# A graph network on one core: bias by a drawn diagonal, and five dense groups under way

**Trace summary.** One profiled execution on the slowest core, in us unless ns is written; L12 is line 12 of the kernel. 1 busy time (PEld: TensorE's weight loads), 2 busy tenths in 40 slices (PEclk: granted clock), 3 DMA queues, 4 the chain that ended last, 5 costly groups with the idle time before them and its releaser, 6 DMA issues. The chain is left out here.

```text
span 4822.5 us, 70778 instructions
## 1 busy us (share of the span) xinstructions
PE 4018.8 (83%) x21307; PEld 2747.4 (57%) x21307; DVE 3738.7 (78%) x9183; ACT 2856.9 (59%) x7332; POOL 2642.5 (55%) x2517
## 2 busy tenths in 40 slices
PE   2999987888888699988766776899999999988876
PEld 1677764566655466665544444677766666644433
DVE  4556657988866689976689989887778888867776
ACT  0677754655565466665546666787755555544444
POOL 1777777887677233357625544544342232237776
PEclk9999987999999799999977888999999999988898
DMA  1555533765533268843336655566644444333322
GB/s 44 152 153 159 151 106 91 157 170 162 155 87 92 62 189 216 215 129 87 87 106 177 175 164 156 155 179 174 172 116 119 116 116 117 110 92 86 87 87 62
DMA packets 746079, 630.68 MB, mean 131 GB/s; under 512 B 76107, under 2 KB 612003, under 8 KB 745702
## 3 DMA queue, kind: packets, MB, share of 16 engines
q1 hardware_dynamic: 682982, 523.82, 38.0%
q0 software_dynamic: 62720, 102.33, 8.6%
HBM read 362.39 MB, written 265.06 MB: 130 GB/s over the span
## 5 line engine op out<-in xcount | busy, mean ns | idle before, releaser
L1216 POOL DMA_INDIRECT edge_rows<-dram_normed_rows,list_last x588 | 588.0, 1000 | 784.4 <-PE banks L1224 524.7
L723 PE MATMUL banks<-centre,line_turned 128*128 128x128 f32 x3136 | 462.2, 295 | 134.2 <-POOL line_turned L801 86.8
L723 PEld LDWEIGHTS banks<-centre,line_turned 128*128 128x128 f32 x3136 | 417.7, 206 | 232.3 <-POOL line_turned L801 122.9
L806 DVE TENSOR_REDUCE line_sums<-line_elu 128x4 f32<-128x512 f32 x588 | 396.6, 678 | 156.5 <-ACT line_elu L745 143.1
L757 ACT ACTIVATE line_elu<-banks,gat_bias 128x512 f32<-128x512 f32 x588 | 399.0, 681 | 188.6 <-PE banks L690 185.2
L670 PEld LDWEIGHTS banks<-line_roots,bias_picks 128*128 128x128 f32 x3136 | 416.8, 203 | 145.7 <-ACT line_roots L738 100.8
L670 PE MATMUL banks<-line_roots,bias_picks 128*128 128x128 f32 x3136 | 450.0, 290 | 48.1 <-ACT line_roots L738 47.7
L801 POOL TENSOR_TENSOR line_turned<-line_turned,line_elu 128x512 f32<-128x512 f32 x196 | 261.4, 1334 | 406.0 <-DVE line_elu L817 388.1
L690 PE MATMUL banks<-line_elu,gat_weights 128*128 128x512 f32 x784 | 430.0, 635 | 35.2 <-DVE line_elu L817 30.1
L1216 POOL DMA_INDIRECT edge_rows<-dram_gat_rows,list_last x392 | 379.8, 969 | 135.1 <-issue 118.7
L795 DVE TENSOR_SCALAR line_elu<-line_elu 128x512 f32<-128x512 f32 x588 | 303.5, 520 | 187.6 <-ACT line_elu L757 182.5
(11 more groups left out here) (308 smaller groups left out, 10040.8 us busy)
## 6 DMA issues: line engine op xcount, KB each, us to landing
edge_rows<-dram_normed_rows SPq DMA_DIRECT2D x245, 256.0 KB, 4.1
dram_gat_rows<-gat_rows SPq DMA_DIRECT2D x196, 264.0 KB, 3.3
line_rows<-in_x SPq DMA_DIRECT2D x196, 256.0 KB
dram_normed_rows<-edge_rows SPq DMA_DIRECT2D x196, 256.0 KB
out<-line_turned SPq DMA_DIRECT2D x195, 256.0 KB, 2.6
gat_state<-dram_gat_state SPq DMA_DIRECT2D x147, 256.0 KB, 4.0
dram_gat_state<-x_turned SPq DMA_DIRECT2D x98, 256.0 KB
dram_gat_state<-gat_state SPq DMA_DIRECT2D x98, 256.0 KB
```

The costliest lines, as they stand in the source:

```text
L723: last = self.nc.tensor.matmul(self.bank(k)[:, self.tile(j)], self.XT[:, k, self.tile(j)], self.w.centre[:, :], start=True, stop=True)
L806: self.nc.vector.tensor_reduce(self.raw[:, k, n, :], tiles_of(self.E[:, k, :]), AX.X, ALU.add).then_inc(self.reduced[n], 1)
L1216: nc.gpsimd.indirect_dma_start(dst[:, j, :], None, table, bass.IndirectOffsetOnAxis(ap=index[:, c * T + j:c * T + j + 1], axis=0)).then_in ...
```

**Starting point.**

| what | us |
|---|---|
| median of 3 runs | 4835.12 |
| the profiled execution | 4824.25 |
| span of its records | 4822.5 |
| TensorE busy | 4018.8 (83%) |
| VectorE busy | 3738.7 (78%) |
| ScalarE busy | 2856.9 (59%) |
| GpSimd busy | 2642.5 (55%) |

**Computes.**

```python
x = _layernorm(x + _L0_gnn_ref(x, edge_index, L0_gnn_W, L0_gnn_att_src, L0_gnn_att_dst, L0_gnn_bias), axis=-1)  # 3 GAT layers, ELU
x = _layernorm(x + _L1_gnn_ref(x, src, dst, L1_gnn_W, L1_gnn_b), axis=-1)            # own row and mean of the neighbours
x = _layernorm(x + _L2_gnn_ref(x, L2_gnn_weight, L2_gnn_self_loop_weight, L2_gnn_bias, edge_index, edge_type_8, 100000), axis=-1)
x = _layernorm(x + _L3_gnn_ref(x, src, dst, L3_gnn_Wq, ...), axis=-1)                # attention over the edges
# a node without an edge gets, from each layer, only what depends on its own row
```

**Modification.** The roots are no longer transposed and spread by a table. A diagonal matrix is drawn in the group's own buffer for each of the four tiles (identity times a root per partition), and one product of a bias matrix with all 512 columns adds the scaled bias. ScalarE draws it with four 128x128 copies; from group 133 on GpSimd draws it with one product of 128x512. The sums of the squares go into the group's own bank, so that no bank is shared and five groups are under way. A group has 11 steps on TensorE, before 13. ELU is kept as ELU + 1, and the biases are corrected for it. In the last GAT sums ScalarE takes relu and exp where VectorE took the bound. The two passes behind GAT hold three chunks where they held two, and the relation pass has its own rows in a second family of steps. All lists of steps are new; dense groups per stage, counted in TensorE's lists:

| stage | before | after |
|---|---|---|
| first rows | 38.2 | 38.6 |
| softmax of layer 0 | 6.2 | 6.0 |
| GAT sums 0 | 25.4 | 27.3 |
| gather 1 | 22.2 | 23.5 |
| softmax of layer 1 | 3.7 | 3.5 |
| GAT sums 1 | 19.0 | 20.6 |
| gather 2 | 22.3 | 27.4 |
| softmax of layer 2 | 4.0 | 3.6 |
| GAT sums 2 | 19.4 | 20.3 |
| mean of the neighbours | 19.6 | 23.7 |
| relations | 15.8 | 1.4 |

```diff
-LANES = 4
-SHARED = 4
+LANES = 5
...
+SCALAR_ELU = range(0, 0)
+POOL_DIAGONALS = (range(133, 196),)
+def pool_draws(b):
+    return any(b in groups for groups in POOL_DIAGONALS)
...
-    def tensor_flip(self, pe, b, n):
-        pe.wait_ge(self.rooted[n], self.rooted.at(n, b))
-        self.wait_shared(pe, b, n)
-        self.nc.tensor.transpose(self.roots(), self.root[:, b % LANES, n, :], self.w.ident[:, :]).then_inc(self.flipped[n], 1)
-
     def tensor_bias(self, pe, b, n):
         k = b % LANES
-        pe.wait_ge(self.flip_kept[n], self.flip_kept.at(n, b))
-        for j in range(T):
-            last = self.nc.tensor.matmul(self.bank(k)[:, self.tile(j)], self.w.picks[:, n, j, :], self.w.rootT[:, k, :],
-                                         start=False, stop=j == T - 1)
-        last.then_inc(self.biased[n], 1)
+        drew = self.pool_drew if pool_draws(b) else self.act_drew
+        pe.wait_ge(drew[n], drew.at(n, self.turn[b]))
+        self.nc.tensor.matmul(self.bank(k), self.w.spread_bias[:, n, :], self.E[:, k, :], start=False, stop=True
+                              ).then_inc(self.biased[n], 1)
...
-    def scalar_flipped(self, act, b, n):
-        act.wait_ge(self.flipped[n], self.flipped.at(n, b))
-        self.nc.scalar.activation(self.w.rootT[0:T, b % LANES, :], self.roots(), ACT.Copy).then_inc(self.flip_kept[n], 1)
+    def scalar_diagonal(self, act, b, n):
+
+        k = b % LANES
+        act.wait_ge(self.rooted[n], self.rooted.at(n, b))
+        for j in range(T):
+            last = self.nc.scalar.activation(self.E[:, k, self.tile(j)], self.w.ident[:, :], ACT.Copy,
+                                             scale=self.root[:, k, n, j:j + 1])
+        last.then_inc(self.act_drew[n], 1)
...
-        self.nc.gpsimd.tensor_tensor(self.XT[:, k, :], self.XT[:, k, :], self.E[:, k, :], ALU.add).then_inc(self.joined[0], 1)
+        nc.gpsimd.tensor_tensor(self.XT[:, k, :], self.XT[:, k, :], self.E[:, k, :], ALU.add).then_inc(self.joined[0], 1)
+        if pool_draws(b):
+            for n in range(2):
+                yield
+                pool.wait_ge(self.rooted[n], self.rooted.at(n, b))
+                nc.gpsimd.tensor_tensor(tiles_of(self.E[:, k, :]), w.ident[:, :].unsqueeze(1).broadcast_to([P, T, D]),
+                                        self.root[:, k, n, :].unsqueeze(2).broadcast_to([P, T, D]), ALU.mult
+                                        ).then_inc(self.pool_drew[n], 1)
...
+            if final:
+                nc.scalar.activation(side(s, i), summed_rows, ACT.Relu, bias=w.last_bias[:, 0:1], scale=-1.0
+                                     ).then_inc(exped[0], 1)
...
+        def bound(s):
+            act.wait_ge(exped[0], exped.at(0, c, s))
+            nc.scalar.activation(side(s, i), side(s, i), ACT.Exp, scale=-1.0).then_inc(lowered[0], 1)
```

More of the change, by code:

```diff
@@ L154 @@
+            "efiifghhiighiiggjjgikhgkjhjkkhijjhkkhilhliiljkililljmmkjlkjmmjkjmlkjmnknklnnloolmnlnoloppoomppnmqqpp"
+            "momnqqmm",
     },
@@ L197 @@
+            "aArtrA",
     },
@@ new lines @@
+            "pJsroJKopqKKoKpoqKLprLLsLpqLAqrApAApqqABqstBBraBBCrtCCrCbsCDaDrDDsrtDEsbsEEEctEFsFsFFtsaFGstbGGtGacG"
+            "HtdHHtHabaHIdtIIaItbaIJabJJcJadJKeaKbKKcdKLbeLLbLfcLAcAAbAdbcABcdBBBceBCcfgCCcCdeCDdfgDDdDefDEehEdEE"
+            "dEFheFFfFgifFGeeGGfGegGHefhHHfgHigfHIfjIIIgIJgjkgJJJghJKgikKKKhjhKLlhLLLiLAhjlAAAhhABhikBBjlBijmBCCi"
+            "CCkiCDiliDDiDjkDEjklEEjEmnEFlFFjFkjlFGklGGkGlmGHnokHHkHlmHInoIIlIpmIJmJJJnJKmpKKoKnKLmnnLLLmmLAmnoAA"
+            "nApnAn",
+        "scalar":
+            "kljAjAjkmjkllnkknllmnAkABlABmABCBBCBklmmCDCCDCklmnoDkDEDkEDlomEpEFElFEmpnFmFGFmGFnoqGGHGqGHnonpqrHnH"
+            "IHrHIonopqInIJrIoJInoprJnJKoJpKJqsppoKoKLKqLKoprsqqLoALLAqLrpApABAqABpqrprstBCBqBCBqrtsaCDCDCaCbsrtD"
+            "rsDEDrEDrstsbEFEEFsEctaFtFGFsGFstbtacGsGHGsHGtabdHaHIHdIHaatbItIJaIJtItbcdJKJJKaJbcbdeKaKLKaLKabecLA"
+            "LLAcLfdbcAcABbABcAbdeBbBCBfCBcgdedCcCDCfDCcdgefDcEDDEDedEhEFEdEFdefdeghFfFGFeGFfifgGGHGeGHefgheiHeHI"
+            "fHIgHfjggIfIJIfgJIjhJkJKJgKJghijkKghKLKgLKhihLlLALhALjlAABAhABihjikhlBhCBBCiBijkCimCDClDCijjkDiDEDiE"
+            "DijklmEFEEFlEnkkjlFlFGFjGFjklmGjGHGnGHkomHkHIHkIHklnomIJIJIlImnpJlJKJlKJmomnpKnKLKmLKnnLLALmLAmnompA"
+            "mAnAnA",
@@ L293 @@
+            "AAmnAopn",
     },
@@ L576, in bias_rows @@
                      stop=False)
-MEANS = 2
-TENSOR_STEPS = 13
-SHARED_STEPS = {6: 0, 9: MEANS, 10: 1}
-def shared_uses():
-    uses, steps = [], {}
-    for stage in ORDER:
-        for letter in stage.get("tensor", ""):
-            if letter.islower():
-                group, step = steps.get(letter, (ord(letter) - ord("a"), 0))
-                if step in SHARED_STEPS:
-                    uses.append((group, SHARED_STEPS[step]))
-                steps[letter] = (group, step + 1) if step + 1 < TENSOR_STEPS else (group + LETTERS, 0)
-    return uses
+SCALAR_ELU = range(0, 0)
+POOL_DIAGONALS = (range(133, 196),)
+def pool_draws(b):
+    return any(b in groups for groups in POOL_DIAGONALS)
 class DenseLine:
@@ L616, in __init__ @@
         self.turned, self.taken, self.joined, self.kept, self.relued = (sig.make(1) for _ in range(5))
-        self.layered, self.exped, self.lowered, self.elued = (sig.make(GAT_LAYERS) for _ in range(4))
+        self.layered, self.exped, self.lowered, self.bounded, self.elued = (sig.make(GAT_LAYERS) for _ in range(5))
         self.centred, self.squared, self.reduced = sig.make(2), sig.make(4), sig.make(3)
         self.spread, self.valued, self.logged, self.rooted = sig.make(1), sig.make(2), sig.make(4), sig.make(4)
-        self.flipped, self.flip_kept, self.biased = (sig.make(2) for _ in range(3))
+        self.biased, self.act_drew, self.pool_drew = (sig.make(2) for _ in range(3))
         self.shifted, self.outed = sig.make(1), sig.make(1)
-        uses = shared_uses()
-        self.shared_before = dict(zip(uses[1:], uses))
+        turns = {True: [], False: []}
+        for b in range(self.groups):
+            turns[pool_draws(b)].append(b)
+        self.turn = {b: n for groups in turns.values() for n, b in enumerate(groups)}
     def rows(self, table, g):
@@ L630, in bank, with sums @@
         return self.ps[:, k, :]
-    def sums(self):
-        return self.ps[:, SHARED, P:P + T]
-    def roots(self):
-        return self.ps[0:T, SHARED, 0:P]
+    def sums(self, k):
+        return self.ps[:, k, 0:T]
     @staticmethod
@@ L698, in tensor @@
         yield
-        self.tensor_flip(pe, b, 0)
-        yield
         self.tensor_bias(pe, b, 0)
         yield
-        pe.wait_ge(self.kept[0], self.kept.at(0, b))
-        nc.tensor.matmul(self.bank(k), w.self_loop[:, :], self.A[:, k, :], start=True, stop=False)
-        yield
         pe.wait_ge(self.squared[1], self.squared.at(1, b))
-        self.wait_shared(pe, b, MEANS)
         for j in range(T):
-            last = nc.tensor.matmul(self.sums()[:, j:j + 1], self.E[:, k, self.tile(j)], w.ones_col[:, :],
+            last = nc.tensor.matmul(self.sums(k)[:, j:j + 1], self.E[:, k, self.tile(j)], w.ones_col[:, :],
                                     start=True, stop=True)
@@ L756, in scalar @@
                 act.wait_ge(self.reduced[2], self.reduced.at(2, b - LANES))
-            nc.scalar.activation(self.E[:, k, :], self.bank(k), ACT.Exp, bias=w.gat_bias[:, l:l + 1]
-                                 ).then_inc(self.exped[l], 1)
+            if b in SCALAR_ELU:
+                nc.scalar.activation(self.E[:, k, :], self.bank(k), ACT.Relu, bias=w.line_bias[:, 1, l:l + 1], scale=-1.0
+                                     ).then_inc(self.exped[l], 1)
+                yield
+                act.wait_ge(self.exped[l], self.exped.at(l, b))
+                nc.scalar.activation(self.E[:, k, :], self.E[:, k, :], ACT.Exp, scale=-1.0).then_inc(self.bounded[l], 1)
+            else:
+                nc.scalar.activation(self.E[:, k, :], self.bank(k), ACT.Exp, bias=w.line_bias[:, 0, l:l + 1]
+                                     ).then_inc(self.exped[l], 1)
         yield
@@ L764, in scalar @@
         self.scalar_root(act, b, 0, self.raw[:, k, 0, :], 0.5)
-        yield
-        self.scalar_flipped(act, b, 0)
+        if not pool_draws(b):
+            yield
+            self.scalar_diagonal(act, b, 0)
         yield
@@ L775, in scalar @@
         self.scalar_root(act, b, 1, self.V[:, k, 0, :], 0.5)
-        yield
-        self.scalar_flipped(act, b, 1)
+        if not pool_draws(b):
+            yield
+            self.scalar_diagonal(act, b, 1)
         yield
@@ L812, in vector @@
         for l in range(GAT_LAYERS):
-            yield
-            self.low(dve, b, l)
-            yield
-            dve.wait_ge(self.lowered[l], self.lowered.at(l, b))
-            nc.vector.scalar_tensor_tensor(self.E[:, k, :], self.bank(k), w.gat_bias[:, l:l + 1], self.E[:, k, :], ALU.add,
+            if b in SCALAR_ELU:
+                yield
```

(144 more changed lines are left out.)

551 lines of the change are left out of this document (258 added, 293 removed).

**Estimate beforehand.** No one engine bounds the kernel; each stage has its own. Sum: -165 - 45 + 35 + 40 + 20 - 10 = -125 us, so about 4705 us, range 4590 to 4810.

**After the run.** The edit saved 0.7% of the run time.

The changed kernel takes 4795.63 us (median of 5 runs, 4786.1 to 4801.77) against 4828.91 us of the kernel before in the same comparison: ratio 0.993, 95% interval 0.9911 to 0.995. It is 33 us faster, where 124 were forecast. The profiled execution took 4800.56 us; the span of its records is 4798.8 us.

A forecast was written before the change was run, and what follows sets the result against it.

The forecast's parts named there:

- the term of the lower bound: GAT stage: the lower bound leaves VectorE, 98 instructions of about 0.45 us, some 45 us off the engine that ends it.
- 14.4 groups are about 165 us off a stage that TensorE fills: Relation stage: new lists leave 1.4 dense groups instead of 15.8; at some 12 us of TensorE each, about 165 us saved.
- forecast +95: Stages receiving the moved groups: +35 mean of neighbours, +40 second gather, +20 GAT sums.
- the first stage's -10: First stage: taken as -10 us, with ScalarE gaining eight copies a group at perhaps 0.41 us, on 87 busy of 120.
- +26 for 35: Mean-of-neighbours stage: 4 more dense groups, forecast to cost +35 us.
- +34 for 40: Second gather stage: 5 more dense groups and GpSimd's two products a group at 1.33 us, forecast to cost +40 us.
- +31 for 20: GAT sums: a few more dense groups, forecast to cost +20 us.
- saves about 0.65 us a group: Dense groups on TensorE: cheaper bias product and two flips gone save about 0.65 us a group, and two waits for ScalarE.
- the rival that the prediction named: Early stages: copies, some 3.3 us a group for 133 groups, make ScalarE end them; kernel takes 4900 us; slower given 0.10.

**Why the prediction was wrong.**

The prediction had the direction right, and the term of the lower bound; it was wrong by the size of its largest term, the dense groups that leave the relation stage, and in what the rest would cost. It forecast -125 us and measured is -33 (-24 between the two profiled spans). Of the 101 us between -125 and -24, 68 are the relation stage's.

**Main cause of the measured outcome.** The gain is the lower bound that left VectorE in the last GAT sums. That stage became 44 us shorter (545 to 501), as forecast at 45. With the bound alone put back on VectorE the changed kernel took 4833.88 us against 4824.54 of the kernel before (ratio 1.0015, interval 1.0005 to 1.0024): nothing of the gain was left. All the rest of the change, the new bias, five groups, the new placing, deeper edge passes and GpSimd's diagonals, comes to about zero: the 97 us that the relation stage gives are lost again in the stages that received its groups. The bound moved alone in the kernel before was not run. The forecast of 45 us came from 98 instructions at about 0.45 us; the rows below give VectorE 53 us, and putting the bound back cost the stage 38, so that the agreement is in part luck. How to see the term ahead: VectorE was busy 504 of the stage's 545 us, ScalarE 372, so 53 us of VectorE's work (31.3 and 22.1 us of the two bounds) could become 61 us of ScalarE's (30.7 and 30.5):

```profile
L1808 DVE TENSOR_SCALAR gat_state<-gat_state 128x512 f32<-128x512 f32 x48 | 31.3, 653 | 2.2 <-ACT gat_state L1915 2.1
...
L1808 DVE TENSOR_SCALAR gat_elu<-gat_elu 128x512 f32<-128x512 f32 x48 | 22.1, 460 | 0.6 <-ACT gat_elu L1915 0.2
```

```profile
L1938 ACT ACTIVATE gat_elu<-gat_elu 128x512 f32<-128x512 f32 x48 | 30.7, 640 | 0.1
L1938 ACT ACTIVATE gat_state<-gat_state 128x512 f32<-128x512 f32 x48 | 30.5, 636 | 0.1
```

(Groups of instructions in this stage, the kernel before and the changed one: busy us, mean ns.)

**The step that failed: "14.4 groups are about 165 us off a stage that TensorE fills".** Measured is 97 us, 6.7 us for each group that left. I had added up the busy times of the dense lines on TensorE, some 12 us a group, and taken a stage in which TensorE is busy 99% as one that gives back all of it. The dense lines in this stage, the kernel before:

```profile
L670 PE MATMUL banks<-line_roots,bias_picks 128*128 128x128 f32 x248 | 32.7, 275 | 0.0
L723 PE MATMUL banks<-centre,line_turned 128*128 128x128 f32 x236 | 31.2, 275 | 0.0
L690 PE MATMUL banks<-line_elu,gat_weights 128*128 128x512 f32 x56 | 29.0, 599 | 0.0
L704 PE MATMUL banks<-line_rows,self_loop 128*128 128x512 f32 x32 | 16.4, 593 | 0.0
L709 PE MATMUL banks<-ones_col,line_elu 128*128 128x1 f32 x128 | 15.2, 240 | 0.0
L697 PE MATMUL banks<-line_turned,sage_centred 128*128 128x512 f32 x28 | 14.3, 594 | 0.0
L690 PE MATMUL banks<-line_turned,gat_weights 128*128 128x512 f32 x26 | 13.3, 594 | 0.0
L664 PE MATMUL banks<-identity,line_root 128*4 128x128 f32 x31 | 8.4, 273 | 1.1 <-ACT line_root L733 1.1
L682 PE MATMUL banks<-identity,line_rows 128*128 128x128 f32 x52 | 7.9, 275 | 0.0
```

They add up to 168 us. Two steps lead from there to 97. The products of different lines overlap: all lines of TensorE in the stage add up to 860 us while it is busy 709, and with no dense group it is busy 580, so that the groups kept it busy 129 us longer. And with no dense group at all the stage still took 616 us, of which TensorE is idle 36 (busy 94%); with the groups it is idle 4 of 713, so that 32 of the 129 us went into time in which it would have waited anyway. The changed kernel stands on that floor (616 us): in this stage there was nothing more to win. TensorE's weight loads come near the size here: 440.6 us in the stage before, 336.9 after, a difference of 104 us beside the 97. That is no rule: in the mean of the neighbours the kernel without dense groups has 80 us less of weight loads than the kernel before (251.4 for 331.5) and is 23 us shorter. The Trainium skill, "Trainium Kernel Development and Optimization", section Performance Expectations, calls matmul busy time a bad metric for how close a kernel is to the roofline, because matmuls are pipelined, and names the busy share of weight loads as one of two good ones; that matmul busy time misleads, this stage bears out by the numbers above, while the page does not speak of the worth of moved work.

**What the stages that received groups pay: forecast +95, or +85 with the first stage's -10; measured +123.** By number the mean of the neighbours (+26 for 35) and the second gather (+34 for 40) were about right, the GAT sums 0 and 1 dearer (+31 for 20), the first stage 10 longer and not 10 shorter, and the first gather (+10), the first softmax (+5) and a gap (+7) not foreseen. With 15 groups taken out where the new lists hold more than the old ones, the changed kernel became 53 us shorter, 3.5 us a group. Of the 26 and 34 us only 17 and 15 came back, so those two terms agree by luck. So a group costs 6.7 us in the relation stage and about half of that elsewhere: moving them should pay, by some 45 us (97 less 53), and that is lost again to something else. The number of groups does not explain it: with the 15 out each stage holds about as many as before, and the second gather with its softmax is still 19 us longer than in the kernel before, GAT sums 1 16, the first stage 12, the first gather and the mean of the neighbours 9 each, some 70 us with the smaller stretches. A part may lie in the edge work itself: with no dense group in either kernel the way to the first GAT sums, GAT sums 1 and the mean of the neighbours are 6 to 8 us longer in the changed one (one execution each, at granted clocks of 0.785 and 0.733). What the rest is, is not settled. ScalarE's copies are not it: with three of the four gone, up to group 133, the changed kernel took 4794.57 us, as with all four. Nor is it GpSimd's drawing: with ScalarE drawing every diagonal it took 4795.35 us. The new lists themselves and five groups under way were not tried apart, and the order of steps left holes where groups were taken out, so that 53 us may be too little.

For GAT sums 1 one part can be read. VectorE is busy 97% of it before and after, and its work grew by 25 us for a stage 28 us longer (before, then after: stretch, length, busy us of TensorE's products, its weight loads, VectorE, ScalarE and GpSimd, granted clock, DMA share, GB/s):

```profile
1722.00:2086.00 364.00, 335.50 (x2046) 248.72 (x2045) 353.72 (x634) 254.41 (x622) 134.91 (x111) 1.00 0.80 216
```

```profile
1749.00:2141.00 392.00, 350.85 (x1860) 240.58 (x1859) 378.42 (x659) 297.94 (x763) 142.75 (x112) 0.98 0.72 203
```

Half of the 25 us is one unchanged line that became slower (the last section); the rest stands beside 1.6 more dense groups.

**The new bias "saves about 0.65 us a group" on TensorE: no gain of time.** TensorE's busy time fell by 60 us, half of the 127 that this gives for 196 groups, and the kernel before with this part alone, ScalarE drawing every diagonal, was slower, 4878.56 us (ratio 1.0115). There ScalarE's copies were the price: with one copy of four it took 4829.35 us, no more than the kernel before. So the rival that the prediction named, copies on ScalarE, is real with four groups under way and the old lists, and is hidden with five groups and lists made for it. I had set the first stage's -10 by ScalarE's free time; in the kernel with this part alone the first stage kept its 661 us, and the copies' cost lay elsewhere, in the GAT sums and the gathers.

**What to carry to other kernels.**

Before work is moved out of a stage, ask what the stage takes with none of it: a run without the movable work gives that floor, and what lies above it is all that moving can win. An engine that is busy 99% of a stage may be busy 94% with the work gone; busy times of overlapping products are not added up. When a change has many parts, undo the one with the clearest account first: here one small shift from a full engine to one with room was worth the whole gain.

**What the runs showed of the hardware.**

The same VectorE instruction on the same shape (the bound on gat_state, 128x512, in GAT sums 1) has a median of 424 ns before and 1266 ns after, by how it meets GpSimd's products. The line's own view, before and after (min/median/max ns):

```profile
L1808 DVE TENSOR_SCALAR gat_state<-gat_state x48: 410/424/1274, 1726.8 to 2083.5; 128x512 f32<-128x512 f32 x48
```

```profile
L1820 DVE TENSOR_SCALAR gat_state<-gat_state x48: 411/1266/1501, 1754.2 to 2138.4; 128x512 f32<-128x512 f32 x48
```

Two of them beside a GpSimd product, in the timeline of the changed kernel (start, us):

```profile
1849.79 1.49 POOL L1816 TENSOR_TENSOR edge_rows<-edge_rows,own_scores 128x512 f32<-128x512 f32 x1
1850.30 1.27 DVE L1820 TENSOR_SCALAR gat_state<-gat_state 128x512 f32<-128x512 f32 x1
...
1856.97 2.04 POOL L788 TENSOR_TENSOR line_turned<-line_turned,line_elu 128x512 f32<-128x512 f32 x1 [5.69 <-DVE line_elu L815]
1857.47 0.42 DVE L1820 TENSOR_SCALAR gat_state<-gat_state 128x512 f32<-128x512 f32 x1
```

The one that begins at 1850.30 ends at 1851.57, 0.3 us behind the end of GpSimd's product (1851.28). The one at 1857.47 lies inside a product too and took 0.42 us; there the product took 2.04 us, beside a median of 1.28 over the whole span, so that it may have waited in its turn. So it goes with all 48 of the changed kernel: the 33 that took over 0.6 us end 0.28 to 0.29 us behind the end of a GpSimd product each, and of the 15 that took 0.41 to 0.43 us, eight meet no product and seven lie over one that ends 0.9 to 1.2 us behind them. So this instruction waits for a product that is ahead of it. Over the stage the line costs 46.0 us after and 33.4 before, for 48 instructions each. The Trainium skill, "SBUF — State Buffer", section Who interferes with whom, has VectorE in a two-port mode, which a tensor_scalar can enter, and GpSimd share a pair of ports: whichever issues first holds it for the whole instruction and the other waits. The waiting agrees with this timeline; in which mode the instruction runs no trace shows. So an engine with time to spare, GpSimd at 143 of 392 us, can lengthen a stage that VectorE ends; how much of the 28 us it made here is not shown, as no run moved GpSimd's products alone.
